# Spectral amplitude and inverse denominator computed as powers on GpSimd

**Profiler page.** The page is one execution under the profiler, slowest core; times in us unless marked ns, Lnnn a source line. Parts: engine busy times, 40 slices in busy tenths (PEclk is TensorE's granted clock), DMA queues, the critical chain, the costliest instruction groups (busy, mean ns, idle before and its releaser), DMA issues.

```text
span 232.7 us, 5721 instructions; the slowest of 8 cores (230.3 to 232.7 us)
## 1 busy us (share of the span) xinstructions
PE 204.7 (88%) x2187; PEld 155.2 (67%) x2187; DVE 188.4 (81%) x367; ACT 159.3 (68%) x287; POOL 102.3 (44%) x164
## 2 busy tenths in 40 slices
PE   6469599577999999999999998989999899999881
PEld 1335366265866878878768777777877767878650
DVE  1035496889698999999989999999788999898872
ACT  2246735458879699998664899957769988867500
POOL 0000051887944772797092437980953380620000
PEclk9999999995899999999999999999999999999998
DMA  4995047994699950041799230408993000003003
GB/s 66 211 305 86 21 113 274 180 231 56 230 237 218 210 94 3 11 128 72 210 232 225 89 40 3 135 10 251 237 221 104 3 1 0 3 13 82 3 0 90
DMA packets 24763, 27.33 MB, mean 117 GB/s; under 512 B 14048, under 2 KB 19552, under 8 KB 24736
## 3 DMA queue, kind: packets, MB, share of 16 engines
q1 hardware_dynamic: 24128, 26.51, 47.3%
q10 hardware_dynamic: 608, 0.46, 0.8%
HBM read 17.78 MB, written 9.18 MB: 116 GB/s over the span
## 4 chain that ended last, share of the span: by engine, by line
PE 40%; DVE 21%; ACT 15%; issue 9%; POOL 2%; ACTq 1%; DMA 1%; DVEq 0%; POOLq 0%
PE t_ps L666 8%; PE s_ps L655 7%; PE o_ps L677 4%; DVE smax L1291 4%; DVE prob L1300 4%; ACT probT L903 3%; PE s_ps L658 3%; PE a_ps L594 3%; PE a_ps L701 2%; ACT prob L897 2%; DVE qk_blocks L1234 2%; PE a_ps L633 2%; DVE att_r L1323 2%; PE a_ps L555 2%; ACT L897 2%
## 5 line engine op out<-in xcount | busy, mean ns | idle before, releaser
L897 ACT ACTIVATE prob<-prob 128x512 f32<-128x512 f32 x64 | 40.3, 630 | 20.1 <-DVE prob L1300 19.6
L1291 DVE TENSOR_REDUCE smax<-s_ps 128x8 f32<-128x512 f32 x64 | 43.4, 678 | 4.5 <-PE s_ps L658 4.4
L903 ACT ACTIVATE probT<-t_ps 128x512 f32<-128x512 f32 x64 | 37.8, 590 | 11.8 <-PE t_ps L666 11.3
L1300 DVE TENSOR_TENSOR prob<-s_ps,smax 128x512 f32<-128x512 f32 x64 | 44.0, 688 | 1.9
L655 PE MATMUL s_ps<-c_ident,c_middle 128*128 128x128 f32 x256 | 42.1, 288 | 3.4 <-DVE prob L1300 3.2
L666 PE MATMUL t_ps<-c_ident,prob 128*128 128x128 f32 x256 | 39.8, 278 | 3.8 <-ACT probT L903 3.8
L655 PEld LDWEIGHTS s_ps<-c_ident,c_middle 128*128 128x128 f32 x256 | 28.6, 146 | 12.9 <-issue 7.4
L666 PEld LDWEIGHTS t_ps<-c_ident,prob 128*128 128x128 f32 x256 | 27.3, 143 | 6.2 <-issue 4.9
L677 PE MATMUL o_ps<-probT,v_op 128*32 128x128 f32 x512 | 27.2, 286 | 0.0
L658 PE MATMUL s_ps<-qk_op 96*128 96x128 bf16 x256 | 25.2, 221 | 0.0
L658 PEld LDWEIGHTS s_ps<-qk_op 96*128 96x128 bf16 x256 | 20.2, 99 | 0.8
(11 more groups left out here) (152 smaller groups left out, 405.7 us busy)
## 6 DMA issues: line engine op xcount, KB each, us to landing
qk_op<-qk_rows SPq DMA_DIRECT2D x24, 256.0 KB, 9.3
qk_rows<-qk_blocks SPq DMA_DIRECT2D x9, 512.0 KB, 3.4
qk_op<-qk_rows SPq DMA_DIRECT2D x6, 512.0 KB, 8.4
out<-out_sb SPq DMA_DIRECT2D x8, 256.0 KB, 7.6
xin<-x SPq DMA_DIRECT2D x6, 256.0 KB, 9.6
qk_op<-qk_rows SPq DMA_DIRECT2D x8, 192.0 KB, 6.5
qk_rows<-qk_blocks SPq DMA_DIRECT2D x3, 384.0 KB, 5.5
c_last<-in_last SPq DMA_DIRECT2D x1, 913.0 KB, 15.0
```

Of the source, the lines that this page charges most:

```text
L897: a(prob[:, u % RING, :], prob[:, u % RING, :], ACT.Exp).then_inc(sm["prob_ready"], 1)
L903: a(probT[:, u % 2, :], t_ps[:, :], ACT.Copy).then_inc(sm["probT_ready"], 1)
L1291: st.did(v_.tensor_reduce(smax[:, u % 2, :], seg, AX.X, ALU.max))
L1300: v_.tensor_tensor(prob[:, u % RING, :].rearrange("p (a j) -> p a j", j=TOK), seg, smax[:, b, :].unsqueeze(2).to_broadcast([P, 2 * R, TOK] ...
```

**Timings so far.**

| | before |
|---|---|
| three runs, median (lowest to highest) | 235.58 us (235.06 to 235.87) |
| the profiled execution's span | 232.7 us |
| PE busy | 204.7 us (88%) |
| DVE busy | 188.4 us (81%) |
| ACT busy | 159.3 us (68%) |
| POOL busy | 102.3 us (44%) |
| chain that ended last | PE 40%, DVE 21%, ACT 15%, issue 9%, POOL 2% |

**Computes.**

```python
x = x + conv3x3(sign(group_norm(x)), sign(w))            # 32 x 64 x 64 x 32
y = group_norm(x)
# channels 0..15: attention in 8x8 windows, 4 heads, with pos_emb, softmax
# channels 16..31, per channel:
fre = rfft2(y2);  amp = abs(fre);  pha = angle(fre)
amp_fea = amp * amp_w + amp_b;  pha_fea = pha * pha_w + pha_b
z = complex(amp_fea * cos(pha_fea) + 1e-8, amp_fea * sin(pha_fea) + 1e-8) + 1e-8
x2 = abs(irfft2(z))
x = x + concat(x1, x2) @ proj_w.T + proj_b
```

**Patch.** GpSimd computes `amp2` as (4 ss) to the power 0.5 and `rec` as the clamped `den` to the power -1, each as a tensor_tensor with an exponent tile of one column broadcast over the 272 columns. ScalarE's Sqrt and VectorE's clamp and two half reciprocals go. The quotient of the next image is now formed at the end of GpSimd's turn, right after its amplitudes, and that of image 0 at the end of the ramp; before, it came at the start of the turn that uses it. `squares` now holds the root, which comes ahead of `rstd_of` in a turn.

```diff
@@ -258,6 +258,8 @@
         ones = sb("ones", [P, P], BF16)
         qk_bias = sb("qk_bias", [P, 1])
         minus_half = sb("minus_half", [P, 1])
+        plus_half = sb("plus_half", [P, 1])
+        minus_one = sb("minus_one", [P, 1])
 
         xin = sb("xin", [P, HWC * C // P])
         sums = sb("sums", [P, S])
...
@@ -869,11 +870,6 @@
                 free(act, "ri_ready", i)
                 a(cos_part[:, :], A[0][:, 0:4 * 2 * NY], ACT.Copy).then_inc(sm["cos_ready"], 1)
 
-            def amplitude(i):
-
-                act.wait_ge(sm["ss_ready"], i + 1)
-                a(amp2[:, :], ss[:, :], ACT.Sqrt, scale=4.0).then_inc(sm["amp_ready"], 1)
-
             def angle(i):
 
                 act.wait_ge(sm["quo_ready"], i + 1)
@@ -943,7 +939,6 @@
                 act.wait_ge(sm["v_ones_ready"], 2)
                 take_values(0, 0)
                 take_cosines(0)
-                amplitude(0)
 
             def turn(prev, cur, nxt, nx2):
                 first, side, last = {}, {}, {}
@@ -959,7 +954,6 @@
                 run(first, at(6, 5, 10), nx2, lambda: sign(nx2))
                 run(first, at(9, 8, 8), cur, lambda: sines(cur))
                 run(first, 9, nxt, lambda: take_cosines(nxt))
-                run(side, at(12, 14, 15), nxt, lambda: amplitude(nxt))
                 run(last, 15, nxt, lambda: take_values(nxt, 0))
                 for u in range(CH):
                     for step in first.get(u, []):
@@ -1054,7 +1048,9 @@
                 pool.wait_ge(sm["ri_ready"], i + 1)
 
                 st.then(tt(sq[:, :, :], ri[:, :, :], ri[:, :, :], ALU.mult))
-                tt(ss[:, :], sq[:, 0, :], sq[:, 1, :], ALU.add).then_inc(sm["ss_ready"], 1)
+                st.then(tt(ss[:, :], sq[:, 0, :], sq[:, 1, :], ALU.add))
+                st.then(times(ss[:, :], ss[:, :], 4.0))
+                st.did(tt(amp2[:, :], ss[:, :], plus_half[:, :].to_broadcast([P, NF]), ALU.pow))
 
             def amplitudes(i):
 
@@ -1066,16 +1062,16 @@
                 st.then(tt(den[:, :], re, sig2[:, :], ALU.mult))
                 st.then(ts(around[:, :], around[:, :], -np.pi, -0.5, ALU.add, ALU.mult))
                 st.then(tt(around[:, :], around[:, :], neg2[:, :], ALU.mult))
-                pool.wait_ge(sm["amp_ready"], i + 1)
-                tt(den[:, :], den[:, :], amp2[:, :], ALU.add).then_inc(sm["den_ready"], 1)
-
+                st.then(tt(den[:, :], den[:, :], amp2[:, :], ALU.add))
+                st.then(ts(den[:, :], den[:, :], HUGE, GUARD, ALU.min, ALU.max))
                 st.then(tt(amp[:, :], amp2[:, :], cs["amp_w"][:, :], ALU.mult))
                 st.then(tt(amp[:, :], amp[:, :], cs["amp_b"][:, :], ALU.add))
 
             def quotient(i):
 
                 im = ri[:, 1, :]
-                pool.wait_ge(sm["rec_ready"], 2 * (i + 1))
+                free(pool, "atan_ready", i)
+                st.then(tt(rec[:, :], den[:, :], minus_one[:, :].to_broadcast([P, NF]), ALU.pow))
                 tt(rec[:, :], im, rec[:, :], ALU.mult).then_inc(sm["quo_ready"], 1)
 
             def phase(i):
@@ -1123,14 +1119,13 @@
                 rstd_of(1)
                 squares(0)
                 amplitudes(0)
+                quotient(0)
 
             def turn(prev, cur, nxt, nx2):
                 if cur == 0:
                     other_parts(nxt)
-                    quotient(cur)
                     phase(cur)
                 elif cur is not None:
-                    quotient(cur)
                     if nxt is not None:
                         other_parts(nxt)
                     phase(cur)
@@ -1144,9 +1139,12 @@
                     rstd_of(nx2)
                 if nxt is not None:
                     amplitudes(nxt)
+                    quotient(nxt)
 
             nc.gpsimd.memset(ones[:, :], 1.0).then_inc(sm["ones_ready"], 1)
             st.did(nc.gpsimd.memset(minus_half[:, :], -0.5))
+            st.did(nc.gpsimd.memset(plus_half[:, :], 0.5))
+            st.did(nc.gpsimd.memset(minus_one[:, :], -1.0))
             st.settle()
             all_turns(ramp, turn)
 
@@ -1255,15 +1253,6 @@
                 free(dve, "arg_ready", i)
                 st.did(v_.tensor_scalar(neg2[:, :], ri[:, 0, :], 0.0, -2.0, ALU.is_lt, ALU.mult))
                 v_.tensor_scalar(around[:, :], ri[:, 1, :], 0.0, TWO_PI, ALU.is_ge, ALU.mult).then_inc(sm["turns_ready"], 1)
-
-            def invert(i, half):
-
-                if half == 0:
-                    dve.wait_ge(sm["den_ready"], i + 1)
-                    st.then(v_.tensor_scalar(den[:, :], den[:, :], HUGE, GUARD, ALU.min, ALU.max))
-                    free(dve, "atan_ready", i)
-                cols = slice(half * NF // 2, (half + 1) * NF // 2)
-                v_.reciprocal(rec[:, cols], den[:, cols]).then_inc(sm["rec_ready"], 1)
 
             def take_p(i, n):
 
@@ -1365,8 +1354,6 @@
             def turn(prev, cur, nxt, nx2):
                 first, mid, side, last = {}, {}, {}, {}
                 at = slots(cur)
-                run(last, 0, cur, lambda: invert(cur, 0))
-                run(last, 0, cur, lambda: invert(cur, 1))
                 run(mid, 0, prev, lambda: add_sums(prev, 0))
                 run(first, at(5, 1, 1), prev, lambda: invert_sums(prev, 0, 0))
                 run(mid, at(3, 1, 1), prev, lambda: invert_sums(prev, 0, 1))
```

More of the change, by code:

```diff
@@ L334, in build @@
             qk_done qkf_ready part1_ready rest_ready part2_ready part3_ready blocks_ready first0_out first1_out first2_out blocks0_out blocks1_out blocks2_out even_rows_in odd_rows_in xn_out xw_in sel_done xw_ready v_done v_ready
-            z_done zs_ready z32_ready u_done us_ready f_done cos_ready ri_ready turns_ready ss_ready amp_ready den_ready
-            rec_ready quo_ready atan_ready arg_ready trig_ready g_ready p_done p_ready y_done x2_ready
+            z_done zs_ready z32_ready u_done us_ready f_done cos_ready ri_ready turns_ready quo_ready atan_ready arg_ready trig_ready g_ready p_done p_ready y_done x2_ready
             s_done diff_ready prob_ready tr_done probT_ready pv_done even_ready au_ready att_ready att_done
```

**Predicted.** VectorE's two passes per score tile set the beat, with TensorE and ScalarE also 80 to 100% busy. ScalarE's 32 us standstill, partly hidden, less 4 to 6 us regained, gave net 22 us more: 258 us, range 228 to 310.

**Outcome.** The edit cost 140.6% of the run time.

The changed kernel takes 566.44 us (median of four, 563.48 to 567.91) against 235.53 us for the kernel before (median of four, 235.06 to 235.87): a ratio of 2.4063, 95% interval 2.3969 to 2.4157. That is 331 us more, far outside the forecast range of 228 to 310 us.

A forecast was written before the change was run, and what follows sets the result against it.

The forecast's parts named there:

- The step that ScalarE stands still at the angle: ScalarE, working in order, waits at the angle for GpSimd's 26.5 us chain: 11.5 + 9 + 6 + 6 = 32 us.
- The free time before Arctan: From an image's squares to Arctan's table load: 20.5 us free for GpSimd's chain, 15 to 17.5 in earlier images.
- The step that prices a power at a tenth of the one-element surcharge per further element: GpSimd's two powers per image: surcharge about 335 ns for one element, 33 ns per element when pipelined, about 9 us each.
- bounds of 1.1 and 90 us: A 272-element power on GpSimd: 1.1 us if the surcharge is paid once, 90 us if paid per element.
- the prediction's own sum: GpSimd's path from squares to angle, 8.5 us plus two powers, less the free time, added over four images: 32 us.
- The break-even at a power of 3 to 6 us: On GpSimd's path from squares to angle, the change breaks even if one power takes 3 to 6 us.
- The step that 4 to 6 us of the removed work come back: Of ScalarE's 10.7 us and VectorE's 9.1 us removed, 4 to 6 us count as time.
- The other side: GpSimd's surcharge mostly fixed, power under 3 us, all in idle time: about 231 us; faster by over 0.3% had chance 0.33.

**Why the prediction was wrong.**

The main cause of the 331 us by which the changed kernel is slower (566.4 against 235.5 us) is the price of the power on GpSimd: 160 ns per element of a partition, 43.7 us for the 272 elements, eight times per core, 350 us, nearly all of it on the path, since the other engines wait for GpSimd's results. With both powers replaced by multiplications of the same shape, and all else as changed, the kernel took 234.7 us. With only the root put back on ScalarE it took 402.0 us. With the powers on half of the columns it took 394.9 us: 160 us more than with multiplications, for 175 us of added GpSimd work.

- **The step that ScalarE stands still at the angle, waiting for GpSimd's quotient: right in kind, too narrow.** ScalarE waited 241 us for the quotient. But the prediction followed only that one path. GpSimd's queue has two more exits. The reciprocal deviation, by which VectorE normalises a later image, stands behind the root, and VectorE waited 82 us for it; the split of image 1's queries and keys stands behind both powers of image 0, and VectorE waited 90 us there. GpSimd was 80% busy and 64% of the chain that ended last. Of the stop the prediction took off some microseconds as hidden under queued scores; measured, at most a tenth of the powers was hidden in any image. The free time before Arctan was misread in part: from the squares to Arctan's start it was 15.0, 17.6, 21.9 and 16.1 us for the four images, where the sum took 15, 17.5, 20.5 and 20.5. That is 3 us in all.

- **The step that prices a power at a tenth of the one-element surcharge per further element, 33 ns, so 9 us each: this step failed.** It was the term that carried the sum, and it measured 160 ns and 43.7 us, five times as much. The only power in the trace before had one element, 555 ns; from one size, a fixed part and a part per element can't be told apart, and the tenth was a guess between bounds of 1.1 and 90 us that the rows did give. The measured sizes (1, 32, 136 and 272 elements: 0.57, 5.43, 22.06 and 43.76 us) put about half of the surcharge of 335 ns on the element. With 43.7 us in the prediction's own sum, the chain from the squares to the quotient is 8.5 + 87.4 = 96 us, less 15 to 20.5 us free, so 80.9 + 78.4 + 75.4 + 75.4 = 310 us over four images, and the kernel at about 540 us: most of the outcome. The Trainium skill ("GPSIMD Engine Reference", section "Elementwise — side-by-side cycle accounting") gives GpSimd about 2.6 cycles per element for a two-input tensor_tensor, and for an add of 2048 elements 4497 ns, 2.2 ns per element by an estimate from that figure. For plain arithmetic the trace is near it: 252 ns at 16 elements and 764 ns at 272 are 2.0 ns per element. A power costs 80 times that, 160 ns: under one and the same instruction name, TENSOR_TENSOR, the ALU operation sets the price.

- **The break-even at a power of 3 to 6 us: too high, as far as the runs go.** With powers on 32 columns, 5.43 us each, the kernel took 262.5 us, 27.8 us more than with multiplications, for 43 us of added work; the prediction's own sum gives about 8.5 us there. No smaller power was run. The gap between a start on GpSimd and the use on ScalarE, 15 to 20.5 us in the trace before, was read as slack of the one path. The other two exits had none: with multiplications in place of the powers, in the changed order, VectorE already waited 2.2 us for the reciprocal deviation and 4.0 us for the split, and with powers of 5.43 us 7.6 and 13.6 us, beside ScalarE's 13.7 us. From 22 us per power upwards over 90% of the added time shows.

- **The step that 4 to 6 us of the removed work come back: wrong in size.** ScalarE lost 4 x 1.71 us for the roots with their tables and four reloads of Exp, not three (12 to 8), 12.0 us in all; VectorE lost 9.1 us. With multiplications in the changed order the gain was none that can be measured (ratio 0.9973, 0.994 to 1.0006), and with the reciprocal deviation and the split ahead of the long section as well it was 1.5 us (ratio 0.9935, 0.990 to 0.9971). From 80 to 200 us the trace before has TensorE busy for 115.6 of 120 us at its full granted clock (1.00, the 2.4 GHz level), and the kernel with multiplications in that last order 117.3 of 120 us. In that stretch there was at most 120 - 115.6 = 4.4 us to win while TensorE's work stays. VectorE, whose two passes per score tile the prediction had setting the beat, was busy for 112.0 us. VectorE's 21% of the chain that ended last was read as its price; with multiplications in the changed order that share fell to 12%, GpSimd's rose from 2% to 9%, and the time stayed. That TensorE is the reason fits these figures, but no run took work from TensorE. The Trainium skill ("ScalarE: Activation LUTs", section "What ACT_TABLE_LOAD costs") puts a table load at about 1283 ns and a drain of about 1380 ns on top. The trace agrees on the load, 1283 ns, and shows no room for the drain: at the root of image 1, Exp ran from 80.16 us for 0.63 us, the load from 80.81 us, and the root from 82.10 us. The eight loads saved here, 10.3 us, were worth next to nothing.

- **The other side, that the surcharge is mostly a fixed entry cost and the kernel takes 231 us: it did not come.** The measured sizes leave a fixed part of 0.3 to 0.4 us. Even had it come, the time would have been about 235 us, by the run with multiplications.

- **The order of GpSimd's steps is not the cause.** With the reciprocal deviation ahead of the root, and image 1's split ahead of image 0's inverse, the kernel still took 572.3 us: ScalarE's wait grew from 241 to 332 us while VectorE's for the deviation fell from 82 to 1 us. Nor is it the broadcast exponent: with the exponent read from a full tile the inverse took 43.8 us.

What stays open: why an element costs 160 ns. No run here looked inside the operation, other exponents than 0.5, -1 and -0.5 were not tried, nor the form with an immediate exponent. Only the two kinds of value that the kernel holds here, the squares' sum and the denominator, were raised over many elements.

**What to carry to other kernels.**

Before moving an elementwise function to GpSimd, time the same operation at two sizes; a one-element power of 0.56 us says nothing on one of 272, which took 43.7 us. A long instruction on an engine that takes its work in order delays all that stands behind it, so follow each semaphore that the engine still has to raise, and not only the one of the moved result. And ask first what the freed engines were worth: here, beside a TensorE that was 96% busy in the middle of the run, 21 us of their work were worth 0 to 1.5 us.

**What the runs showed of the hardware that was not expected.**

- GpSimd's power is linear in the elements of a partition at 160 ns each, against 2.0 ns for a plain operation, and it does not depend on whether the exponent is 0.5 or -1, or comes as a column or a tile (means of 43.72 to 43.84 us in all of them).
- TensorE's clock fell with the idle time. While GpSimd ran the first inverse nothing else did, and the granted clock there was 0.50, the 1.2 GHz level:

```profile
93.50:137.30 43.80, 0.00 (x0) 0.00 (x0) 0.00 (x0) 0.00 (x0) 43.72 (x1) 0.50 0.00 0
```

  Over the run it was 0.694 on that core against 0.981 on the profiled core before. The same 2187 matmuls were busy for 217.5 us instead of 204.7, the first group of a score tile's matmuls for 309 ns each instead of 288. That is 13 us more of TensorE's busy time, of 331, and follows from the wait. The Trainium skill ("TensorE: Matmul & The Clock Gate", section "What's actually happening") says that the throttled state is the default and that activity releases it, and the trace agrees: where the page of the changed kernel reads 0 for PE, the clock reads 5 or 6, and in the slices with 7 or more for PE it reads 6 to 9.
